# Differential attention: the second softmax map scaled on GpSimd and added to the first by an accumulating SBUF transfer

### Which function is being tuned?

```python
# B, S, D = 2, 2048, 512; 16 heads of 32; f32 throughout
xn = _layernorm(x, axis=-1)
# attention: two maps per head, one subtracted from the other
attn1 = jax.nn.softmax(jnp.einsum('bhqd,bhkd->bhqk', q1, k1) / scale, axis=-1)
attn2 = jax.nn.softmax(jnp.einsum('bhqd,bhkd->bhqk', q2, k2) / scale, axis=-1)
lam = lambda_param.reshape(1, NUM_HEADS, 1, 1)
out = jnp.einsum('bhqk,bhkd->bhqd', attn1 - lam * attn2, v)
out = out.transpose(0, 2, 1, 3).reshape(B, S, D_MODEL)
# result: residual + attention + mixture of 32 experts with a shared expert
x = x + out @ o_w.T + _L0_ffn_ref(xn, ...)
```

### What was edited?

GpSimd scales all of E2 by c in one tensor_scalar instruction, and then issues one DMA per tile that adds the 128 x 2048 f32 (1 MB) of E2 to E1 in SBUF. TensorE turns E1 alone and waits for that transfer. The joins on VectorE and GpSimd and the accumulating transposes are gone. VectorE reads quarter 0 of every tile; it takes 1/s1 straight from the sums; the third product of a pair (meet 2) stands later in TensorE's order.

```diff
-DVE_READS = [(t, 0) for t in (0, 2, 3)]
-DVE_JOINS = [0, 1, 3]
+DVE_READS = [(t, 0) for t in range(TPB)]
+SENT = 0
...
-                added = n == 1 or n == 0 and t in DVE_JOINS
-                if n == 0 and added:
-                    pe.wait_ge(joined, i * len(DVE_JOINS) + DVE_JOINS.index(t) + 1)
-                elif n == 0:
-                    pe.wait_ge(scaled, (i * 4 + t) * 2 + 1)
-                elif n < 3:
-                    pe.wait_ge(scaled, (i * 4 + t) * 2 + n)
+                if n == 0:
+                    pe.wait_ge(summed[t], i * 16 + 16)
...
-                    last = pe.matmul(p_t[n % 2][:, c, :], p[t][0][:, at:at + P], ident[:, :], start=True, stop=added,
-                                     is_transpose=True)
-                    if not added:
-                        last = pe.matmul(p_t[n % 2][:, c, :], p[t][1][:, at:at + P], ident[:, :], start=False, stop=True,
-                                         is_transpose=True)
+                    last = pe.transpose(p_t[n % 2][:, c, :], p[t][0][:, at:at + P], ident[:, :])
...
                 if here:
                     half(i, t, 0)
-                if t % 2 == 0 and met:
-                    meet(met[0], met[1] // 2, 2)
...
                 if t % 2 == 0 and met:
+                    meet(met[0], met[1] // 2, 2)
                     meet(met[0], met[1] // 2, 3)
...
+                if m == 0 and t % 2 == 0 and (not isinstance(i, int) or i):
+                    act.wait_ge(kept, i * 2 - 2 + t // 2 + 1)
+                    act.wait_ge(coefs, i * 8 - 8 + 2 * t + 4)
...
-                    dve.tensor_copy(keep[:, j, :], recip[:, 2 * j:2 * j + 2, 0]).then_inc(kept, 1)
...
-                    dve.reciprocal(recip[:, last[1], :], sums[:, last[1], :]).then_inc(recipd, 1)
+                    lt = last[1]
+                    dve.reciprocal(recip[:, lt:lt + 1], sums[:, lt, 1:2]).then_inc(recipd, 1)
...
-                if last and last[1] in DVE_JOINS:
-                    dve.wait_ge(coefs, (last[0] * 4 + last[1]) * 3 + 2)
-                    p1, p2 = (p[last[1]][m][:, 0:S // 4] for m in range(2))
-                    dve.scalar_tensor_tensor(p1, p2, coef[:, 0:1], p1, ALU.mult, ALU.add).then_inc(joined, 1)
...
+                    dve.reciprocal(keep[:, j, :], sums[:, 2 * j:2 * j + 2, 0]).then_inc(kept, 1)
...
-                pool.tensor_tensor(p[t][1][:, g], p[t][1][:, g], coef[:, 0:1].broadcast_to([P, g.stop - g.start]), ALU.mult).then_inc(coefs, 1)
-                pool.wait_ge(coefs, 3 * n + 3)
-                pool.tensor_tensor(p[t][0][:, g1], p[t][0][:, g1], p[t][1][:, g1], ALU.add).then_inc(scaled, 1)
-                pool.tensor_tensor(p[t][1][:, g23], p[t][1][:, g23], coef[:, 0:1].broadcast_to([P, HALF]), ALU.mult).then_inc(scaled, 1)
+                pool.tensor_tensor(coef[:, t:t + 1], coef1[:, :], recip[:, t:t + 1], ALU.mult).then_inc(coefs, 1)
+                pool.wait_ge(coefs, 2 * n + 2)
+                stand(pool, passed)
+                pool.tensor_scalar(p[t][1][:, SENT:S], p[t][1][:, SENT:S], coef[:, t:t + 1], 1.0, ALU.mult, ALU.mult).then_inc(scaled, 1)
+                pool.wait_ge(scaled, n + 1)
+                stand(pool, passed)
+                pool.dma_start(p[t][0][:, :], p[t][1][:, :], accum_op=ALU.add).then_inc(summed[t], 16)
```

More of the change, by code:

```diff
@@ L523, in attend @@
         sums = sb("sums", [P, TPB, 2])
-        recip = sb("recip", [P, TPB, 2])
+        recip = sb("recip", [P, TPB])
         coef1 = sb("coef1", [P, 1])
-        coef = sb("coef", [P, 1])
+        coef = sb("coef", [P, TPB])
         keep = sb("keep", [P, 2, 2])
@@ L536, in attend @@
         q_in = [sem(f"q_in{t}") for t in range(TPB)]
-        scores, lifted, expd, recipd, coefs, scaled = map(sem, ("scores", "lifted", "expd", "recipd", "coefs", "scaled"))
-        joined = sem("joined")
+        scores, lifted, expd, coefs, scaled, joined = map(sem, ("scores", "lifted", "expd", "coefs", "scaled", "joined"))
+        recipd = sem("recipd")
+        summed = [sem(f"summed{t}") for t in range(TPB)]
         turned, read_dve, read_act, av_done, o_read, folded, o_ready, kept = map(
@@ L751, in step @@
             def step(i, t):
-                here, last, old, met, left = (tile_of(i, t, b) for b in (0, 1, TURN, MEET, LEAVE))
+                here, last, old, left = (tile_of(i, t, b) for b in (0, 1, TURN, LEAVE))
                 if here:
@@ L760, in step @@
                     lift(i, t, 1)
[L761 to L765, removed]
-                    dve.tensor_copy(keep[:, j, :], recip[:, 2 * j:2 * j + 2, 0]).then_inc(kept, 1)
                 if last:
-                    if t % 2 and met:
-                        dve.wait_ge(kept, met[0] * 2 + met[1] // 2 + 1)
                     dve.wait_ge(expd, (last[0] * 4 + last[1]) * 2 + 2)
-                    dve.reciprocal(recip[:, last[1], :], sums[:, last[1], :]).then_inc(recipd, 1)
+                    lt = last[1]
+                    dve.reciprocal(recip[:, lt:lt + 1], sums[:, lt, 1:2]).then_inc(recipd, 1)
                 if here:
                     lift(i, t, 2)
-                if last and last[1] in DVE_JOINS:
-                    dve.wait_ge(coefs, (last[0] * 4 + last[1]) * 3 + 2)
-                    p1, p2 = (p[last[1]][m][:, 0:S // 4] for m in range(2))
-                    dve.scalar_tensor_tensor(p1, p2, coef[:, 0:1], p1, ALU.mult, ALU.add).then_inc(joined, 1)
                 if t % 2 and left:
@@ L785, in step @@
                        .then_inc(o_ready, 1)
+                if t % 2 and old:
+                    j = old[1] // 2
+                    dve.wait_ge(expd, (old[0] * 4 + 2 * j + 1) * 2 + 2)
+                    if not isinstance(old[0], int) or old[0]:
+                        dve.wait_ge(o_ready, old[0] * 2 + j - 1)
+                    dve.reciprocal(keep[:, j, :], sums[:, 2 * j:2 * j + 2, 0]).then_inc(kept, 1)
                 if here:
@@ L814, in scale @@
                 pool.tensor_tensor(coef1[:, :], sums[:, t, 0:1], lamb[:, bass.ds(h, 1)], ALU.mult).then_inc(coefs, 1)
-                pool.wait_ge(coefs, 3 * n + 1)
+                pool.wait_ge(coefs, 2 * n + 1)
                 pool.wait_ge(recipd, n + 1)
[L817 to L820, removed]
-                pool.tensor_tensor(p[t][1][:, g], p[t][1][:, g], coef[:, 0:1].broadcast_to([P, g.stop - g.start]), ALU.mult).then_inc(coefs, 1)
-                pool.wait_ge(coefs, 3 * n + 3)
-                pool.tensor_tensor(p[t][0][:, g1], p[t][0][:, g1], p[t][1][:, g1], ALU.add).then_inc(scaled, 1)
-                pool.tensor_tensor(p[t][1][:, g23], p[t][1][:, g23], coef[:, 0:1].broadcast_to([P, HALF]), ALU.mult).then_inc(scaled, 1)
+                pool.tensor_tensor(coef[:, t:t + 1], coef1[:, :], recip[:, t:t + 1], ALU.mult).then_inc(coefs, 1)
[5 more added lines that the diff above has]
+                pool.dma_start(p[t][0][:, :], p[t][1][:, :], accum_op=ALU.add).then_inc(summed[t], 16)
             with pool.Fori(0, B) as b:
```

### What did one profiled run look like?

One profiled execution on the slowest core, in us unless ns is written; L12 is line 12 of the kernel. 1 busy time (PEld: TensorE's weight loads), 2 busy tenths in 40 slices (PEclk: granted clock), 3 DMA queues, 4 the chain that ended last, 5 costly groups with the idle time before them and its releaser, 6 DMA issues. The chain is left out here.

```text
span 4975.7 us, 119871 instructions
## 1 busy us (share of the span) xinstructions
PE 4863.8 (98%) x36176; PEld 3726.3 (75%) x36176; DVE 3656.6 (73%) x7302; ACT 3397.9 (68%) x4858; POOL 2759.3 (55%) x2779
## 2 busy tenths in 40 slices
PE   8999799999999999999999999999998999999998
PEld 6888577777777777777777777777776999998766
DVE  4444699999999999999999999999995322321115
ACT  3333599999999999999999999999995211111111
POOL 3222477887778877788777777778772000000110
PEclk9999899999999999999999999999999999998999
DMA  8665221112111221122111211121113001004977
GB/s 282 201 204 195 79 60 43 45 42 59 42 45 42 55 46 45 43 47 55 44 43 43 59 42 45 43 60 43 44 42 96 34 30 38 34 30 142 281 219 279
DMA packets 418607, 412.81 MB, mean 83 GB/s; under 512 B 123123, under 2 KB 330995, under 8 KB 412416
## 3 DMA queue, kind: packets, MB, share of 16 engines
q1 hardware_dynamic: 381184, 365.72, 26.1%
q0 software_dynamic: 16256, 21.30, 1.7%
q10 hardware_dynamic: 21120, 25.17, 1.5%
HBM read 281.50 MB, written 160.71 MB: 89 GB/s over the span
## 5 line engine op out<-in xcount | busy, mean ns | idle before, releaser
L714 ACT ACTIVATE attend_p<-attend_p,attend_nmax 128x2048 f32<-128x2048 f32 x1024 | 2057.0, 2009 | 187.5 <-DVE attend_p L748 187.5
L644 PE MATMUL attend_p_t<-attend_ident,attend_p 128*128 128x128 f32 x8192 | 1654.2, 278 | 10.1 <-ACT attend_aT L708 2.7
L622 PE MATMUL attend_p_s<-attend_k,attend_q 128*128 (+1 forms) x4096 | 1461.6, 438 | 23.8 <-DMA attend_q<-qd 21.5
L644 PEld LDWEIGHTS attend_p_t<-attend_ident,attend_p 128*128 128x128 f32 x8192 | 1061.2, 140 | 491.1 <-ACT attend_aT L708 239.2
L748 DVE TENSOR_SCALAR_CACHE_REDUCE attend_p<-attend_p_s,attend_low 128x1024 f32<-128x1024 f32 x1024 | 1303.3, 1273 | 60.9 <-PE attend_p_s L622 60.5
L748 DVE TENSOR_SCALAR_CACHE_REDUCE attend_p<-attend_p_s 128x1024 f32<-128x1024 f32 x1024 | 1243.3, 1214 | 55.5 <-PE attend_p_s L622 55.5
L647 PE MATMUL attend_p_t<-attend_ident,attend_p 128*128 128x128 f32 x4608 | 1068.0, 272 | 0.0
L708 ACT ACTIVATE attend_aT<-attend_p_t 128x512 f32<-128x512 f32 x1664 | 940.8, 590 | 67.1 <-PE attend_p_t L647 65.5
L824 POOL TENSOR_TENSOR attend_p<-attend_p,attend_coef 128x1024 f32<-128x1024 f32 x512 | 969.6, 1894 | 0.0
L823 POOL TENSOR_TENSOR attend_p<-attend_p 128x512 f32<-128x512 f32 x512 | 783.8, 1531 | 40.0
L647 PEld LDWEIGHTS attend_p_t<-attend_ident,attend_p 128*128 128x128 f32 x4608 | 650.3, 141 | 47.9
(11 more groups left out here) (169 smaller groups left out, 6769.1 us busy)
## 6 DMA issues: line engine op xcount, KB each, us to landing
attend_k<-kd SPq DMA_DIRECT2D x128, 512.0 KB, 8.0
attend_q<-qd SPq DMA_DIRECT2D x2048, 32.0 KB, 2.2
qd<-project_both SPq DMA_DIRECT2D x64, 512.0 KB, 2.9
kd<-project_both SPq DMA_DIRECT2D x64, 512.0 KB, 2.8
experts_ewg<-in_wge SPq DMA_DIRECT2D x32, 704.0 KB, 6.1
experts_ewu<-in_wue SPq DMA_DIRECT2D x32, 704.0 KB, 7.3
shared_sxT<-xnt_d SPq DMA_DIRECT2D x16, 1024.0 KB, 4.9
experts_ewd<-in_wde SPq DMA_DIRECT2D x32, 512.0 KB, 3.9
```

The lines of the kernel that those rows point to most:

```text
L622: last = pe.matmul(p_s[n % 2][:, c * 512:(c + 1) * 512], q[t][:, n // 2, :], k[:, bass.ds((i // BPB) % 2, 1), n // 2, at:at + 512].rearran ...
L644: last = pe.matmul(p_t[n % 2][:, c, :], p[t][0][:, at:at + P], ident[:, :], start=True, stop=added, is_transpose=True)
L714: act.activation(p[t][m][:, :], p[t][m][:, :], ACT.Exp, bias=nmax[:, t, m:m + 1], scale=-1.0, accum_out=sums[:, t, m:m + 1]).then_inc(expd, 1)
```

### What were the times without the change?

| | |
|---|---|
| median of 3 runs | 4977.76 us (4974.3 to 4978.8) |
| profiled execution | 4977.32 us, span 4975.7 us |
| TensorE, VectorE, ScalarE, GpSimd busy in the whole span | 98%, 73%, 68%, 55% |
| busy in 1000 us in the middle of attend (2000 to 3000 us) | TensorE 997.76, VectorE 963.09, ScalarE 931.02, GpSimd 797.15 us |
| DMA engines' mean busy share in that stretch | 0.21, 47 GB/s |
| granted TensorE clock in that stretch | 1.00 |

### Did it help?

Change in run time: +11.0%.

The changed kernel takes 5519.45 us (5513.62 to 5545.95) against 4977.32 us: ratio 1.1097, 95% interval 1.1078 to 1.1115. It is slower by 542 us, where 138 us less had been forecast.

What follows compares the result with a forecast made beforehand. TensorE was taken to set the pace at 6.27 us per tile, with ScalarE's 5.7 us the new floor. Allowing for the added chain, 6.0 us was taken: 0.27 x 512 = 138 us less, 4840 us, range 4720 to 5200.

Steps and rivals of the forecast that it cites:

- TensorE's stream sets the pace: In mid-attention, TensorE is busy almost without gap at 6.27 us per tile; dropping nine accumulating transposes saves about 1.1 us.
- ScalarE is the floor: In attention, after the change, ScalarE loses a 0.15 us read and bounds a tile at 5.7 us; VectorE 5.56 us.
- The chain from the coefficient to the turn: Added serial path per tile: scaling, issue and 1 MB transfer, 7.7 to 8.7 us, against 8.4 us free.
- The scaling: First link of the added chain: GpSimd scales 2048 elements with one operand, estimated at 2 to 3 us.
- The term that was mis-sized: Last link of the added chain: the 1 MB transfer, priced at 4.9 us like a plain load.
- the issue's 0.8 us: Middle link of the added chain: issuing the transfer after the scaling, about 0.8 us.
- the prediction's own loop: In attention, from a turn to the turn three tiles later; it spreads a lateness over three tiles.
- the shorter TensorE work: In that loop, TensorE's reduced work per tile gives back about 0.5 us.
- The rival: At the tile's transfer: accumulating takes twice as long, 8 us or more; kernel about 5250 us; chance of slower 0.44.

### Why was the prediction wrong?

The main cause of the loss of 542 us is that adding in the transfer makes it hold the 16 DMA engines 5.17 us per tile where a plain 1 MB transfer holds them 2.69 us, and land 7.3 us after its issue in place of 4.5, too late for the turn on TensorE that waits for it. With a plain transfer at the same place, which leaves the addition out, the kernel took 5041.57 us in place of 5519.45. The second cause is the k loads of each head, which hold the same engines 10 us at one go and delay a tile's transfer by about as much. The attention stage has 32 heads of 16 tiles. By the time of one head:

```
before                                                        100.5 us
the change without its transfer                                92.4 us    -8.05 x 32 = -258 us
with the accumulating transfer, without the k loads           106.9 us   +14.42 x 32 = +461 us
with both, as changed                                         117.6 us   +10.75 x 32 = +344 us
```

The sum is +548 us; the kernels' times are 4977, 4718, 5193 and 5519 us. The two causes hardly depend on each other: with plain transfers the same k loads cost 10.0 us per head (92.4 to 102.4). None of the kernels that compute the whole result was faster than the one before; the best, with the transfer in two halves, took 5136 us.

- *TensorE's stream sets the pace; without the accumulating transposes ScalarE is the floor at 5.7 us per tile.* Right. With the transfer taken out a tile takes 5.78 us, and TensorE is busy 91% of it, 5.27 us against 5.2 forecast. ScalarE is busy 5.62 us (97%) against 5.7, and VectorE 5.67 us (98%) against 5.56, so the two share the floor.

- *The chain from the coefficient to the turn is 7.7 to 8.7 us against 8.4 us free.* This is the step that failed; the trace has 10.3 us. The scaling was right (estimated 2 to 3 us, measured 1.98 us for 2048 elements). The term that was mis-sized is the transfer: 4.9 us was taken from a plain 1 MB load, and an accumulating one takes 7.3. Two smaller errors cancel by luck: 0.8 us of idle time in front of the scaling and of the issue was missed, and the issue's 0.8 us was added although the time to landing already counts from the start of the issue. Put into the prediction's own loop, the chain accounts for the steady part. A tile's turn delays the scores, and so the coefficient, of the tile three later, and that tile's chain delays its own turn. What lies between a turn and the coefficient three tiles later was 3 x 6.27 - 8.4 = 10.4 us, less 0.5 for the shorter TensorE work: (10.3 + 9.9) / 3 = 6.7 us per tile. With the k loads left out the kernel has 10.3 and 9.75 us, and 6.68 us per tile. This also says why issuing the transfer in two halves helps so much (5136 us, although it moves the same bytes): the first quarter is turned as soon as the first half has landed, and the undisturbed tiles are back at 5.8 us.

- *The rival: an accumulating transfer takes twice as long, 8 us or more, the chain 12 us, a tile 6.8 us and the kernel 5250 us.* Its mechanism was the truth for its part, and the forecast took the other side: 1.9 times the time on the engines and 7.3 us to landing, with 6.68 us per tile and 5193 us when the k loads were left out. That 6.8 us came so near is luck in part. The chain was 10.3 us and not 12, and a chain of 12 us gives (12 + 9.9) / 3 = 7.3 us per tile by the same loop. The Trainium skill, "Collectives: The Full Stack", section "The bandwidth ceiling: the fold count and why AG ≠ RS ≠ AR", says of reduce steps that their add does not cost by itself, but that it needs two source reads, and so runs at half the rate of a copy (it gives 1.93). This case's ratio of the time on the engines, 5.17 / 2.69 = 1.92, agrees, though inside one core's SBUF; that the second read is the mechanism here is that page's account, and no run here shows it apart.

- *The other traffic was left out.* The prediction priced the transfer as if the engines were free. Their mean share of 0.21 hides its shape: once per head four k loads of 512 KB go out within 2.7 us. They are 10 us of all 16 engines (the queue's time with them less the time without: 0.235 x 5544.3 - 0.193 x 5196.0 = 300 us for 30 heads). Nothing waited for them before, as k is needed a block later. Now a transfer that TensorE needs stands in the same engines behind them. Even a plain one then releases TensorE 13.5 us after its issue, and TensorE stands 8.4 us; so a kernel with plain transfers, otherwise at 5.8 us per tile, took 5042 us, slower than before. With the four loads issued one per tile, still with plain transfers, it took 4810 us, 95.2 us per head in place of 102.4.

- *The lateness goes round the loop of three tiles.* In the changed kernel every third tile takes 8.6 us and the two behind it 5.4 to 6.7. That looks like a further loss and is hardly one: three such tiles take 20.4 to 21.2 us together, and the loop takes 20.0 us in the kernel without the k loads, where they are nearly even (6.0 to 7.1 us). Of the 10.75 us that the k loads cost per head, 9.6 us (16.4 - 6.8) are the one gap. With slack (plain transfers, or halves) the pattern is not there: one tile is late, the next takes 0.5 us more, and the others are on time.

- *Changing the order alone did not repair it.* With accumulating halves the engines' share is 1.03, and issuing the k loads one per tile gave 5178 us against 5136 us. Steady transfers leave about 0.4 us per tile: the halves hold the engines 5.4 of 5.8 us. In the one order that was tried the k loads stand beside the v load, and the other twelve tiles of a head were undisturbed, so a wider spread stays open, and so does a smaller transfer.

- *The clock* is a consequence, and was not in the prediction. In the changed kernel's stretch of 1000 us it was granted at 0.91: 171 us are at the lower level of 1.2 GHz. That is 7 to 14 us at each long wait, beginning within the wait, and in between stretches of 3.4 us behind waits of about 2.3 us, in many heads once in three tiles. There a pair of score matmuls takes 1.20 us and not 0.71, and that time lies in the loop between a turn and the coefficient three tiles later. Where no time at the lower level falls into a loop of three tiles, a tile takes 6.6 us; where 2 to 5 us of it do, 7.0 us. About nine tiles of a head are of the second kind, an estimate of 3 us per head, of 17, beside what the clock adds at the gap. Which part of the 0.4 us is the clock and which is other lateness, no run here separates.

### What carries over to other kernels?

Price a transfer that adds as two transfers in the DMA engines' time, which all other transfers share, and add the difference to its landing (here 7.3 us against 4.5 for 1 MB within SBUF). When a transfer moves onto the path between two engines, list what else uses the DMA queues, by burst and not by mean share: a 2 MB prefetch that nobody waited for cost 10 us per head as soon as a transfer stood behind it. When the chain is late by a little, release its first part early; two halves with the same bytes gave back 383 us of 542. And look for the loop that a late transfer closes: its length divided by the tiles that it spans is the time of a tile.

### What did the runs show of the hardware?

- The accumulate in SBUF costs the DMA engines 1.92 times a plain transfer (5.17 against 2.69 us per MB over 16 engines, packets of 8192 bytes at 0.63 against 0.31 us), and GpSimd 0.87 us in place of 0.58 us per issue. A plain one lands in 4.5 us when no k load is ahead of it. The Trainium skill, "DMA: Bandwidth & Descriptors", section "Anatomy of one DMA — SWDGE (gpsimd) path", fits a transfer issued from GpSimd by 2.0 us plus bytes over 436 GB/s, an estimate of 4.4 us for 1 MB; the plain transfer agrees, the accumulating one (7.3 us) is 2.9 us over it.
- GpSimd scales 128 x 2048 f32 by one value per row in 1.98 us (0.97 ns per element of a row), where the multiplication by a broadcast second operand took 1.89 us for 128 x 1024.
- In the changed kernel the clock fell to 1.2 GHz for 3.4 us again and again behind waits of TensorE of about 2.3 us, 171 of 1000 us in all with the long waits; before, with TensorE busy 998 of the same 1000 us, it never fell in them.
- The k loads move 2 MB in 10 us of all 16 engines, in packets of 16384 bytes that take 1.2 us each; the plain transfer moves 1 MB in 2.69 us, in packets of 8192 bytes at 0.31 us. What makes the large packets slow was not tried.
